# Expert layer in tiles of 192 tokens, second product with stationary weights

### What is the reference?

```python
logits = x @ Wr + br                      # x here: layer-normed, 1024 x 256
idx = jnp.argmax(logits, axis=-1)         # one expert for each token
gates = softmax(logits)[idx]
for ei in range(8):
    h = gelu(xf @ W1[ei] + b1[ei])        # 256 -> 1024, exact gelu
    y = h @ W2[ei] + b2[ei]               # 1024 -> 256
    out = out + y * (gf * (idxf == ei))[:, None]
x = x + out
```

### What does the change do?

A tile has 192 slots, held as two halves of 96 partitions; the positions are counted in multiples of 192, and the number of tiles of an expert follows from that. The first product has 192 moving columns. In the second product a 128 x 128 block of W2 is stationary and 192 columns of hidden values move, so the result comes out with its 256 features in partitions, as two groups of 128; VectorE adds the bias as a column for each group, and TensorE turns the result back by four transposes in the next tile, after the second chunk of its first product. VectorE then weights it and adds the residual for each half, and GpSimd writes the halves by two indirect DMAs. The rows of a tile come by two loads: the normed rows, and the residual with gate and token number, the latter in two buffers in place of a copy by GpSimd. ScalarE's queue issues both after the fourth gelu of a tile, behind waits for the transposes, the weighted result of the tile before and the copy of the token numbers. The next tile's transposes stand between the two feature groups of the second product. The table of the gelu is loaded ahead of the loops. Bias b2 moves from the rows' table to the columns' table.

```diff
@@ -35,7 +35,10 @@
 HG, KD, VD = 4, 64, 128
 E, F = 8, 1024
 BIG = 1.0e9
-MAXT = E - 1 + N // P
+TH = 96
+TS = 2 * TH
+MAXT = E + (N - E) // TS
+SLOTS = (MAXT + 1) * TS
 AB = 128
 WX = 2 * D + 2
 
...
@@ -2105,16 +2108,17 @@
         pri = sb("pri", [P, E, E])
         posi = sb("posi", [P, NT], U32)
         ends = sb("ends", [1, E + 1], mybir.dt.int32)
-        xs = sb("xs", [P, WX])
-        xk = sb("xk", [P, 2, D + 2])
-        row = sb("row", [P, 1], U32)
+        xs = sb("xs", [P, 2, D])
+        xk = sb("xk", [P, 2, 2, D + 2])
+        row = sb("row", [P, 2], U32)
         ids = sb("ids", [P, NT], U32)
-        xts = sb("xts", [P, 2, KC, P])
-        hb = sb("hb", [P, FC, P])
-        yb = sb("yb", [P, D])
+        xts = sb("xts", [P, 2, KC, TS])
+        hb = sb("hb", [P, FC, TS])
+        yt = sb("yt", [P, KC, TS])
+        yb = sb("yb", [P, 2, D])
         s = ln_sems(sem, "ln")
-        z = sems("small ids xcopy kept row rows_out logits lg mx sh ex se rse eq cand ix hot rank tot run cmp more cnt pri first posa "
-                 "posb posh pos posi ends scattered xs xst xts hid act ypr yb2 yb stored")
+        z = sems("small ids xcopy row rows_out logits lg mx sh ex se rse eq cand ix hot rank tot run cmp more cnt pri first posa "
+                 "posb posh pos posi ends scattered xs xst xts hid act ypr yt ytp yb stored xk held")
         s_w = [sem(f"w{e}") for e in range(E)]
         block = ctx.enter_context(nc.Block())
 
...
@@ -2147,6 +2151,7 @@
 
         @block.gpsimd
         def _(pool):
+            pool.memset(xk[:, 1, :, :], 0.0).then_inc(z["held"], 1)
             for t in range(NT):
                 pool.tensor_copy(xb[:, t, D:2 * D], c.x[:, t, :]).then_inc(z["xcopy"], 1)
             pool.wait_ge(z["ids"], 16)
...
@@ -2157,23 +2162,19 @@
             for t in range(NT):
                 pool.indirect_dma_start(slots, bass.IndirectOffsetOnAxis(ap=posi[:, t:t + 1], axis=0),
                                         xb[:, t, :], None).then_inc(z["scattered"], 16)
-            pool.wait_ge(z["xs"], 16)
-            pool.tensor_copy(xk[:, 0, :], xs[:, D:WX]).then_inc(z["kept"], 1)
 
             def write(e, i):
-                pool.wait_ge(z["xs"], i * 16 + 32)
+                pool.wait_ge(z["xk"], i * 16 + 16)
                 pool.nop(nofuse=True)
-                pool.tensor_copy(xk[:, bass.ds((i + 1) % 2, 1), :].rearrange("p b n -> p (b n)"), xs[:, D:WX]).then_inc(z["kept"], 1)
-                pool.wait_ge(z["kept"], i + 1)
-                pool.nop(nofuse=True)
-                pool.tensor_copy(row[:, :], xk[:, bass.ds(i % 2, 1), D + 1:D + 2].bitcast(U32).rearrange("p b n -> p (b n)")
+                pool.tensor_copy(row[0:TH, :], xk[0:TH, bass.ds(i % 2, 1), :, D + 1:D + 2].bitcast(U32).rearrange("p b j n -> p (b j n)")
                                  ).then_inc(z["row"], 1)
                 pool.wait_ge(z["row"], i + 1)
-                pool.wait_ge(z["yb"], i + 2)
+                pool.wait_ge(z["yb"], i + 3)
                 pool.nop(nofuse=True)
-                pool.indirect_dma_start(out, bass.IndirectOffsetOnAxis(ap=row[:, 0:1], axis=0), yb[:, :], None,
-                                        bounds_check=N - 1, oob_is_err=False).then_inc(z["stored"], 16)
-                pool.wait_ge(z["stored"], i * 16 + 16)
+                for j in range(2):
+                    pool.indirect_dma_start(out, bass.IndirectOffsetOnAxis(ap=row[0:TH, j:j + 1], axis=0), yb[0:TH, j, :], None,
+                                            bounds_check=N - 1, oob_is_err=False).then_inc(z["stored"], 16)
+                pool.wait_ge(z["stored"], i * 32 + 32)
                 pool.nop(nofuse=True)
                 pool.sem_inc(z["rows_out"], 1)
             tiles(pool, write)
...
@@ -2185,22 +2186,32 @@
             act.wait_ge(z["sh"], NT)
             act.activation(ex[:, :, :], sh[:, :, :], ACT.Exp).then_inc(z["ex"], 1)
             act.sem_inc(z["act"], 4)
-            act.sem_inc(z["rows_out"], 1)
-
+            act.sem_inc(z["yb"], 1)
+            act.sem_inc(z["rows_out"], 2)
+
+            act.preload_act_table_set("gelu_and_others")
             act.wait_ge(z["scattered"], 16 * NT)
-            act.dma_start(xs[:, :], slots[0:P, :]).then_inc(z["xs"], 16)
+            act.dma_start(xs[0:TH, :, :], slots[0:TS, 0:D].rearrange("(j p) n -> p j n", p=TH)).then_inc(z["xs"], 16)
+            act.dma_start(xk[0:TH, 0, :, :], slots[0:TS, D:WX].rearrange("(j p) n -> p j n", p=TH)).then_inc(z["xk"], 16)
 
             def hidden(e, i):
-                act.wait_ge(z["xst"], i + 1)
-                act.wait_ge(z["kept"], i + 1)
-                act.nop(nofuse=True)
-                act.dma_start(xs[:, :], slots[bass.ds(i * P + P, P), :]).then_inc(z["xs"], 16)
                 for m in range(FC):
                     act.wait_ge(z["hid"], i * FC + (m + 1))
-                    act.activation(hb[:, m, :], bank[m % 4][:, 0:P], ACT.Gelu, bias=c.col("f_b1", e * FC + m)
+                    act.activation(hb[:, m, :], bank[m % 4][:, 0:TS], ACT.Gelu, bias=c.col("f_b1", e * FC + m)
                                    ).then_inc(z["act"], 1)
+                    if m == 3:
+                        act.wait_ge(z["xst"], i + 1)
+                        act.wait_ge(z["yb"], i + 2)
+                        act.wait_ge(z["row"], i + 1)
+                        act.wait_ge(z["xk"], i * 16 + 16)
+                        act.nop(nofuse=True)
+                        act.dma_start(xs[0:TH, :, :], slots[bass.ds(i * TS + TS, TS), 0:D].rearrange("(j p) n -> p j n", p=TH)
+                                      ).then_inc(z["xs"], 16)
+                        act.dma_start(xk[0:TH, bass.ds((i + 1) % 2, 1), :, :].rearrange("p b j n -> p (b j) n"),
+                                      slots[bass.ds(i * TS + TS, TS), D:WX].rearrange("(j p) n -> p j n", p=TH)).then_inc(z["xk"], 16)
             end = tiles(act, hidden)
             act.wait_ge(z["xs"], end * 16 + 16)
+            act.wait_ge(z["xk"], end * 16 + 16)
             act.nop(nofuse=True)
 
         @block.vector
...
@@ -2251,7 +2262,7 @@
             dve.reduce_sum(first[:, :], pri[:, :, :], AXX).then_inc(z["first"], 1)
             dve.wait_ge(z["first"], 1)
             dve.wait_ge(z["posa"], 1)
-            dve.scalar_tensor_tensor(posm[:, :, :], first[:, :].unsqueeze(1).to_broadcast([P, NT, E]), float(P),
+            dve.scalar_tensor_tensor(posm[:, :, :], first[:, :].unsqueeze(1).to_broadcast([P, NT, E]), float(TS),
                                      posm[:, :, :], ALU.mult, ALU.add).then_inc(z["posb"], 1)
             dve.wait_ge(z["posb"], 1)
             dve.tensor_tensor(posh[:, :, :], posm[:, :, :], hot[:, :, :], ALU.mult).then_inc(z["posh"], 1)
...
@@ -2262,28 +2273,38 @@
             dve.tensor_tensor(ends[:, 0:E], first[0:1, :], cnt[0:1, :], ALU.add).then_inc(z["ends"], 1)
             dve.memset(ends[:, E:E + 1], 0).then_inc(z["ends"], 1)
 
-            def turned(i, slot):
-
-                dve.wait_ge(z["xst"], i + 1)
-                dve.tensor_copy(xts[:, slot, :, :].rearrange("p k n -> p (k n)"), bank[4][:, 0:D]).then_inc(z["xts"], 1)
+            turned_x = bank[4][:, 0:KC * TS]
+            dve.wait_ge(z["held"], 1)
+            dve.memset(yt[:, :, :], 0.0).then_inc(z["yt"], 1)
             dve.wait_ge(z["xst"], 1)
-            dve.tensor_copy(xts[:, 0, :, :].rearrange("p k n -> p (k n)"), bank[4][:, 0:D]).then_inc(z["xts"], 1)
-            dve.sem_inc(z["yb"], 1)
+            dve.tensor_copy(xts[:, 0, :, :].rearrange("p k n -> p (k n)"), turned_x).then_inc(z["xts"], 1)
+
+            def finish_(i):
+                dve.wait_ge(z["ytp"], i + 1)
+                dve.wait_ge(z["rows_out"], i + 1)
+                dve.nop(nofuse=True)
+                dve.wait_ge(z["xk"], i * 16 + 16)
+                dve.nop(nofuse=True)
+                kept = xk[0:TH, bass.ds((i + 1) % 2, 1), :, :].rearrange("p b j n -> p (b j) n")
+                for j in range(2):
+                    k = kept[:, j, :]
+                    m = dve.scalar_tensor_tensor(yb[0:TH, j, :], bank[6][0:TH, j * D:(j + 1) * D], k[:, D:D + 1], k[:, 0:D],
+                                                 ALU.mult, ALU.add)
+                m.then_inc(z["yb"], 1)
 
             def out_(e, i):
+                finish_(i)
                 dve.wait_ge(z["xst"], i + 2)
-                dve.tensor_scalar(xts[:, bass.ds((i + 1) % 2, 1), :, :].rearrange("p b k n -> p (b k n)"), bank[4][:, 0:D],
+                dve.nop(nofuse=True)
+                dve.tensor_scalar(xts[:, bass.ds((i + 1) % 2, 1), :, :].rearrange("p b k n -> p (b k n)"), turned_x,
                                   1.0, None, ALU.mult).then_inc(z["xts"], 1)
                 dve.wait_ge(z["ypr"], i + 1)
-                dve.wait_ge(z["rows_out"], i + 1)
-                dve.tensor_tensor(yb[:, :], bank[5][:, 0:D], c.row("f_b2", e * D, D), ALU.add).then_inc(z["yb2"], 1)
-                dve.wait_ge(z["yb2"], i + 1)
```

(66 more changed lines are left out.)

### What did one profiled run look like?

One profiled execution on the slowest core, in us unless ns is written; L12 is line 12 of the kernel. 1 busy time (PEld: TensorE's weight loads), 2 busy tenths in 40 slices (PEclk: granted clock), 3 DMA queues, 4 the chain that ended last, 5 costly groups with the idle time before them and its releaser, 6 DMA issues. The chain is left out here.

```text
span 749.6 us, 20622 instructions
## 1 busy us (share of the span) xinstructions
PE 612.3 (82%) x8510; PEld 459.0 (61%) x8510; DVE 387.0 (52%) x915; ACT 332.2 (44%) x901; POOL 133.6 (18%) x210
## 2 busy tenths in 40 slices
PE   4679999988999999994789898958959540679996
PEld 2456666654666666663567645737858440669995
DVE  6446787864354444523479746696562561012121
ACT  1335565552445545441468637444742420323342
POOL 2011120003000000001433442074102014011221
PEclk9879999999999999996799998987988865799999
DMA  5950000007300000000300000000000076971110
GB/s 158 340 174 3 3 2 2 3 15 225 58 1 2 1 2 1 2 1 10 129 2 2 3 0 1 3 3 2 3 0 1 0 239 224 373 251 56 45 52 24
DMA packets 33165, 45.28 MB, mean 60 GB/s; under 512 B 7998, under 2 KB 26175, under 8 KB 32960
## 3 DMA queue, kind: packets, MB, share of 16 engines
q1 hardware_dynamic: 28672, 33.23, 13.6%
q0 software_dynamic: 2256, 7.37, 3.1%
q10 hardware_dynamic: 2160, 3.60, 1.7%
HBM read 36.83 MB, written 7.89 MB: 60 GB/s over the span
## 5 line engine op out<-in xcount | busy, mean ns | idle before, releaser
L388 ACT ACTIVATE a_pr<-a_bank,a_nms 128x160 f32<-128x160 f32 x128 | 49.1, 391 | 41.4 <-DVE a_nms L724 38.2
L2200 ACT ACTIVATE f_hb<-f_bank,cols 128x128 f32<-128x128 f32 x96 | 35.0, 367 | 59.8 <-PE f_bank L2318 54.9
L2318 PE MATMUL f_bank<-f_xts,f_w 128*128 x384 | 51.0, 290 | 0.8 <-DVE f_xts L2270 0.8
L2318 PEld LDWEIGHTS f_bank<-f_xts,f_w 128*128 128x128 f32 x384 | 49.8, 206 | 1.7 <-issue 1.2
L2328 PE MATMUL f_bank<-f_w,f_hb 128*128 128x256 f32 x192 | 43.8, 381 | 0.0
L628 DVE TENSOR_REDUCE a_negmx<-a_bank 128x2 f32<-128x320 f32 x64 | 30.5, 476 | 22.8 <-PE a_bank L860 22.8
L2328 PEld LDWEIGHTS f_bank<-f_w,f_hb 128*128 128x128 f32 x192 | 36.0, 192 | 4.4
L408 ACT ACTIVATE a_lnv<-ln_mv,a_eps 128x1 f32<-128x1 f32 (+1 forms) x26 | 7.7, 295 | 62.7 <-DVE ln_mv L550 62.6
L2279 DVE TENSOR_TENSOR f_yb<-f_bank,rows 128x256 f32<-128x256 f32 x12 | 5.1, 425 | 58.1 <-PE f_bank L2328 58.1
L359 POOL TENSOR_TENSOR a_spr<-a_linv,a_hm 128x128 f32<-128x128 f32 x32 | 12.1, 398 | 123.9 <-DVE a_linv L677 111.1
L971 PE MATMUL a_bank<-b_wq,a_xtb 128*128 128x512 f32 x64 | 30.6, 624 | 2.9 <-ACT a_ct L481 2.9
(11 more groups left out here) (384 smaller groups left out, 1478.5 us busy)
## 6 DMA issues: line engine op xcount, KB each, us to landing
f_w<-in_f_w SPq DMA_DIRECT2D x16, 1024.0 KB, 10.2
slots<-a_zero POOLq DMA_DIRECT2D x1, 4112.0 KB, 18.6
f_xs<-slots ACTq DMA_DIRECT2D x13, 257.0 KB, 2.7
a_ct<-in_ctxt SPq DMA_DIRECT2D x15, 160.0 KB, 5.4
rows<-in_rows SPq DMA_DIRECT2D x1, 2120.0 KB, 10.1
x<-in_x SPq DMA_DIRECT2D x2, 512.0 KB, 5.2
b_wq<-in_b_wq SPq DMA_DIRECT2D x1, 1024.0 KB, 6.3
b_wk<-in_b_wk SPq DMA_DIRECT2D x1, 1024.0 KB, 9.5
```

Source lines behind the costliest of these rows:

```text
L388: i = act.activation(pr[:, p, j, k, :], s_bank[j][:, k * KW:(k + 1) * KW], ACT.Exp, bias=nms[:, p, j, k:k + 1], accum_out=rsum[:, p, 2 * j ...
L2200: act.activation(hb[:, m, :], bank[m % 4][:, 0:P], ACT.Gelu, bias=c.col("f_b1", e * FC + m)).then_inc(z["act"], 1)
L2318: j = pe.matmul(bank[m % 4][:, 0:P], w1[:, e, kk, m * P:(m + 1) * P], xts[:, bass.ds(i % 2, 1), kk, :].rearrange("p b n -> p (b n)"), star ...
```

### How fast was the old version?

| | |
|---|---|
| median of 3 runs | 753.15 us (751.59 to 755.13) |
| profiled execution, its own time | 751.34 us |
| span of that execution's profile | 749.6 us |
| TensorE matmul busy | 612.3 us (82%) |
| VectorE busy | 387.0 us (52%) |
| ScalarE busy | 332.2 us (44%) |
| GpSimd busy | 133.6 us (18%) |
| DMA, mean over the span | 60 GB/s |
| matmuls of the first product (line 2318), busy | 51.0 us |
| matmuls of the second product (line 2328), busy | 43.8 us |
| gelu (line 2200), 96 of 367 ns, busy | 35.0 us |

### Faster or slower?

Slower: a run takes 5.4% more time than it did.

The kernel takes 794.19 us (791.14 to 796.3, 4 runs) against 753.05 us (751.59 to 755.13): the ratio is 1.0541, 95% interval [1.0496, 1.0586]. It became 5.4% slower. The profiled execution has a span of 791.3 us against 749.6 us before, 41.7 us more.

A forecast was written before the change was run, and what follows sets the result against it. TensorE was taken to bound the tile loops, with a new halt in ScalarE's queue; nine tiles of about 14.5 us with slower first ones make 135 us, the longer tail adds 2.4, 36 us more: 788 us, range 766 to 805.

The forecast's parts named there:

- The main cause: ScalarE's queue, after the fourth gelu: halts until this tile's token numbers are copied, going on at about 8.5 us.
- Nothing is won for a token: TensorE, steady tile: 11.3 us for 192 tokens against 10.9 before, so only the padding decides.
- The forecast's other side: Tile loops: no expert over 192 tokens, halt hidden, eight tiles of 11.3 us, about 751 us; faster had chance 0.06.
- Nine tiles are likeliest: Tile loops: one expert probably has over 192 tokens, so nine tiles, 1728 slots against 1536.
- The step that failed: GpSimd's sixth and seventh stores: about 200 rows together, at most 128 in the seventh, so the sixth probably over 64.
- the sum: Tile loops and tail: nine tiles with slower first ones make 135 us, the longer tail adds 2.4; 36 us more.
- About 14.5 us a tile: Tile with the halt: ScalarE resumes at 8.5 us, rows land 2.8 us later, transposes and second feature group follow.
- the estimate of 4.6: GpSimd, from a store to the next token-number copy: 4.6 us with the second store, 3.3 before.
- waits for rows: Tile loops before the change: some 14 of 101 us went to waiting for rows while the weights were loading.
- The tail behind the last matmul: End of the kernel, after the loops: a longer tail adds 2.4 us.

### Why was the prediction right or wrong?

The measured time, 794.2 us, lies in the range of 766 to 805 around 788, and slower was forecast. Two of the steps to that number were wrong, and their errors nearly cancelled.

The main cause was named and it holds: ScalarE's queue halts between the fourth and the fifth gelu of a tile until GpSimd has copied this tile's token numbers, and GpSimd copies them only after the stores of the tile before have landed. In the trace that is 7.16 us between the two gelus and 4.19 us of pause on TensorE in a tile. With the wait asking for the copy of the tile before, and nothing else changed, the kernel took 751.9 us, the same as before the change (ratio 0.9997, [0.9967, 1.0027]): the one wait costs all of the 41 us, part of it by the clock, as told below. It does not harm by holding back gelus alone: with the waits and the loads behind the last gelu the kernel took 795.0 us, because TensorE then stood 4.0 us a tile before the next rows.

"Nothing is won for a token" held. Without the wait a tile of 192 takes 11.20 us of an unbroken TensorE, forecast 11.3; 128 tokens took 7.25 us before, which is 10.9 us for 192. The forecast's other side, eight tiles with the halt hidden at about 751 us, is what that run measured. That it comes out even is a balance: in tiles of 128 with the wait released the new form took 773.8 us, 21.7 us more than before, and larger tiles give that back.

"Nine tiles are likeliest" was wrong. There are eight, told by 64 gelus at eight a tile, so no expert has over 192 tokens. The step that failed read the rows stored in two tiles off the bytes that all transfers moved in two stretches: 719 KB (37 GB/s times 7.2 us and 58 times 7.8), less two loads of 257 KB, left 205 KB, taken as 200 stored rows. Two things were wrong in it. The 257 KB of the load are KB of 1024 bytes (128 rows of 514 numbers of four bytes), those of GB/s times us are of 1000, so the two loads take 526 of the 719 KB and leave 193. And not all of the rest is rows. In the trace of before, the view of queues keeps the bytes of the same 15 us apart (packets, MB, share of the 16 DMA engines):

```profile
q10 hardware_dynamic: 288, 0.53, 13.6%
q0 software_dynamic: 96, 0.16, 3.1%
q8 instruction: 1, 0.02, 0.4%
q14 instruction: 2, 0.02, 0.3%
```

The two loads are the 0.53 MB. GpSimd's stores, the only transfers of the software queue in these 15 us, are 0.16 MB, some 150 to 160 rows of 1024 bytes; the rest is instructions. In the stretch of the sixth store alone that queue shows:

```profile
q0 software_dynamic: 48, 0.03, 1.5%
```

That is some 30 rows, and not over 64. This step put one tile of 14.5 us too many into the sum.

"About 14.5 us a tile" was too short: the six tiles behind the first two took 15.3 to 17.1 us, most 16.7 to 17.1. (The first two, with the weights still loading, took 14.9 and 22.0.) One error is the way to the fifth gelu, which started 10.2 to 10.8 us into these tiles where 8.5 was forecast. The stores begin at 4.2 to 4.4 us, and the sum had 3.6. From the first store to the copy of the token numbers it took 4.5 to 4.7 us in five of the six tiles and 5.07 in one, so the estimate of 4.6 held. From that copy to the fifth gelu it took 1.5 to 1.9 us, 1.0 of it from the first load's issue to the gelu, where the sum had 0.3. In the tile that kept the full clock this makes 15.32 us in place of 14.5.

The larger error is the clock, for which nothing stood in the sum. Behind a pause of 4.19 us the eight next matmuls took 2.93 us at a granted clock of 0.51, where they take 1.46 at 1.00. Six of the seven tiles with a pause lost 1.4 us or more of matmul time to it; the seventh is the one of 15.32 us. The loops of the kernel before had shown it already, in the view of stretches:

```profile
641.16:742.24 101.08, 93.08 (x600) 86.65 (x600) 15.10 (x34) 37.54 (x98) 17.14 (x35) 0.95 0.40 134
```

The forecast called the 14 us that these loops hold beyond twelve steady tiles of 7.25 us "waits for rows". Only 8.0 us of them are idle time of TensorE (101.08 less 93.08); the other 6 are slower matmuls, with a clock of 0.74 in the first 13.3 us.

Eight tiles of the forecast's kind would have made about 774 us. That 788 came within 6 us of the measured time is luck: the tile too many made up for tiles too short.

The tail behind the last matmul grew by 3.4 us (2.4 forecast), for the result is turned, weighted and stored in two parts; with one of the two stores left out it grew by 1.5. The sum had nothing for the start: the first rows take 6.1 us from issue to arrival in place of 4.0, and the first tile begins 2.4 us later; no run isolates why.

### What carries over to other kernels?

The wait in ScalarE's queue stopped all that stood behind it there: 7.16 us without a gelu, for the sake of a load. Before a wait is put between compute instructions, follow what it waits for back to its first cause, and ask for the oldest event that makes the buffer free, not for the newest that happens to be counted. Here one tile's difference in a semaphore's value was worth 42 us of 794. When tile sizes change, count the padded slots from something exact (loop trips, gelus) or from the queue that carries the rows, with all bytes in one unit: the total of all transfers gave 205 KB where the stores were about 160.

### What did the runs show of the hardware that was not expected?

The pauses cost more than their length, by TensorE's clock. From the view of stretches of the changed kernel (start and end, length, busy time and records of TensorE, its weight loads, VectorE, ScalarE and GpSimd, then TensorE's granted clock, the share of DMA and GB/s). The first line has eight matmuls of a second product without a pause ahead of them, the second the pause of a later tile, the third the eight matmuls behind that pause:

```profile
702.99:704.45 1.46, 1.46 (x10) 1.17 (x8) 0.00 (x0) 0.00 (x0) 0.87 (x1) 1.00 0.25 72
719.77:723.97 4.20, 0.01 (x2) 0.01 (x1) 0.00 (x0) 0.48 (x2) 0.18 (x1) 0.94 0.12 18
723.97:726.90 2.93, 2.93 (x10) 2.84 (x11) 0.00 (x0) 0.88 (x3) 0.00 (x0) 0.51 0.36 118
```

The first line runs at 2.4 GHz (1.00); the third at about 1.2 GHz (0.51), after 4.2 us in which TensorE did next to nothing. The price isn't the same in each tile, and the length of the pause alone does not tell it: with pauses of 3.6 to 7.7 us six tiles of seven slowed down, and the one that did not had 3.85; with one of the two stores left out, with pauses of 2.6 to 3.0 us and a first one of 6.5, three of seven did, one of them behind 2.70 us. Over the loops, the same 576 records took 104.9 us here and 92.5 with the wait released, at clocks of 0.88 and 0.98: 12.4 us, three tenths of what the wait costs the loops (41.7). The Trainium skill (TensorE: Matmul & The Clock Gate, Part 1, What's actually happening) puts it so: "the default state is throttled, and activity releases the throttle." The trace agrees in that the clock was 0.51 behind a pause and 1.00 in a tile without one.

From the issue of the tile's second store to the release of GpSimd the chain of waits of the changed kernel shows 2.0 to 2.3 us in the later tiles, and 6.0 us while the weights still load, with 302 GB/s in that stretch (start, duration, what):

```profile
663.92 6.03 DMA out_dram<-f_yb,f_row
...
718.09 2.30 DMA out_dram<-f_yb,f_row
```

The Trainium skill (DMA: Bandwidth & Descriptors, section Anatomy of one DMA — SWDGE (gpsimd) path) gives a fixed part of about 2.0 us for a transfer of GpSimd; the trace agrees for the later tiles. The first took three times that; no run isolates the load of the weights as the reason.
